# First feed-forward stage of a conditioned block chain: earlier statistics and row norms, two transpose banks, condition steps in another PSUM bank

### What does this kernel compute?

```python
# block L0; t is cond_1024 (16 x 256); ada_w is 256 x 1536
emb = jnp.dot(jax.nn.silu(t), ada_w) + ada_b
shift_msa, scale_msa, gate_msa, shift_mlp, scale_mlp, gate_mlp = jnp.split(emb, 6, axis=-1)
norm = _ln(x) * (1.0 + scale_msa[:, None]) + shift_msa[:, None]
h = jax.nn.gelu(jnp.dot(norm, ssm_w1) + ssm_b1, approximate=False)   # 256 -> 256
x = x + gate_msa[:, None] * (jnp.dot(h, ssm_w2) + ssm_b2)            # 256 -> 256
norm2 = _ln(x) * (1.0 + scale_mlp[:, None]) + shift_mlp[:, None]     # stage 1 starts here, 256 -> 512 -> 256
...
# blocks L1, L2, L3 (attention and feed-forward stages) each take such a product of the condition
```

### Which lines change?

Stage 0 gets a body of its own for each engine. VectorE normalises the rows of group `g + 3` ahead of the transposed low half of each chunk, and takes the statistics of group `g + 4` after both chunks; the condition step's VectorE part moves from behind the first chunk to the end of the body. Transposes alternate between both row banks. The condition steps use `bank[3]`, and the hidden chunks of this stage turn over three banks instead of four. The load of the gates is issued one body earlier.

```diff
@@ -197,7 +197,7 @@
         bank += [s_banks[:, i, :] for i in range(2)]
         bank += [ctx.enter_context(nc.psum_tensor(f"bank{i}", [P, 512], F32)) for i in range(4, 8)]
         T_BANKS = [bank[7], bank[6]]
-        C_BANK = bank[6]
+        C_BANK = bank[3]
 
         def w_tiles(p):
 
...
@@ -388,21 +388,13 @@
                 return T_BANKS[0] if early(b, 1) else PROJ[1]
             if p == L1_ATTN + 1 and early(b, GB):
                 return PROJ[j]
-            return T_BANKS[0] if lone_bank(p, b) else T_BANKS[j]
-
-        def lone_bank(p, b):
-
-            return p == 0 and not early(b, 2 * GB) or p == 1 and early(b, 2 * GB)
+            return T_BANKS[j]
 
         def ln_transpose(pe, p, b, j):
             u = p * BATCH + b
             pe.wait_ge(ln_xn, u + 1)
-            if not early(u, 1):
-                lone = lone_bank(p, b) or p == 1 and early(b, 2 * GB + 1)
-                if lone or not early(u, GB):
-                    pe.wait_ge(ln_lo, u if lone else u + 1 - sets(p, b))
-            if p == 1 and isinstance(b, int) and b == 2 * GB + 1:
-                pe.wait_ge(c_done, len(STEPS))
+            if not early(u, GB):
+                pe.wait_ge(ln_lo, u + 1 - sets(p, b))
             T = t_bank(p, b, j)
             for c in range(DC):
                 for k in range(TPB):
...
@@ -594,15 +586,28 @@
         def ring(p, i, c):
             return (chunks(p) * i + c) % HRING
 
+        def u_bank(p, g, i, c):
+
+            r = ring(p, i, c)
+            return U_BANKS[chunk_no(p, g, c) % 3 if p == 0 else (1, 2, 0, 3)[r] if p == 1 else r]
+
+        def wait_u_bank(pe, p, g, c):
+
+            n = chunk_no(p, g, c)
+            depth = HRING - 1 if n < CHUNK_BASE[1] + HRING - 1 else HRING
+            if n == CHUNK_BASE[1] + HRING - 1:
+                pe.wait_ge(c_done, len(STEPS))
+            elif not early(n, depth):
+                pe.wait_ge(h_lo, n + 1 - depth)
+
         def ff_hidden(pe, p, g, i, c):
             w1, _ = w_tiles(p)
             n = chunk_no(p, g, c)
             if c == 0:
                 pe.wait_ge(ln_lo, p * BATCH + GB * g + GB)
-            if not early(n, HRING):
-                pe.wait_ge(h_lo, n + 1 - HRING)
+            wait_u_bank(pe, p, g, c)
             for k in range(DC):
-                last = split3(pe, U_BANKS[ring(p, i, c)][:, :], [w[:, k, c * P:(c + 1) * P] for w in w1],
+                last = split3(pe, u_bank(p, g, i, c)[:, :], [w[:, k, c * P:(c + 1) * P] for w in w1],
                               [m[:, k, :] for m in nT[i]], k == 0, k == DC - 1)
             last.then_inc(u_mm, 1)
 
...
@@ -787,8 +793,6 @@
                             ln_unit(name, eng, *u)
                         if nxt and not (first and p == L1_ATTN + 1 and c < HRING - LOOK):
                             ff_hidden(eng, *nxt)
-                        if p == 0:
-                            cond_tensor(eng, C * g + c)
                         if ends and c == C - 2:
                             head_unit(name, eng, p + 1, 0)
                         ff_output(eng, p, g, i, c)
...
@@ -870,24 +865,111 @@
                 if name == "sync":
                     if g == 0:
                         weights_load(eng, p + 1, 0)
-                    for j in range(GB):
-                        if not early(GROUP_BASE[p] + g, 2):
-                            eng.wait_ge(x_new, GB * (GROUP_BASE[p] + g - 1))
-                        if p == 0 and g == 0 and j == 0:
-                            eng.wait_ge(c_stored, 16 * STORED[0])
-                        eng.dma_start(gates[:, GB * i + j, :],
-                                      gate_scratch[p, bass.ds(GB * g + j, 1), :].to_broadcast([P, 2 * D])
-                                      ).then_inc(gate_loaded[GB * i + j], 16)
+                    gate_rows(eng, p, g, i)
                     for s in loads_of(p, g):
                         weights_load(eng, p + 1, s)
-                    if p == 0:
-                        cond_sync(eng, g)
                     if p == L3_FF:
                         if prev:
                             x_store(eng, p, g - 1)
                         if left == 0:
                             x_store(eng, p, g)
             return body
+
+        def gate_rows(sp, p, g, i):
+
+            for j in range(GB):
+                if not early(GROUP_BASE[p] + g, 2):
+                    sp.wait_ge(x_new, GB * (GROUP_BASE[p] + g - 1))
+                if p == 0 and g == 0 and j == 0:
+                    sp.wait_ge(c_stored, 16 * STORED[0])
+                sp.dma_start(gates[:, GB * i + j, :],
+                             gate_scratch[p, bass.ds(GB * g + j, 1), :].to_broadcast([P, 2 * D])
+                             ).then_inc(gate_loaded[GB * i + j], 16)
+
+        def xb_add(pool, p, g, i):
+
+            for j in range(GB):
+                pool.wait_ge(gate_loaded[GB * i + j], gate_count(p, g, i))
+                if not early(GROUP_BASE[p] + g, 1):
+                    pool.wait_ge(x_new, GB * (GROUP_BASE[p] + g))
+                pool.tensor_tensor(rows_of(xb[:, j, :]), rows_of(xs(GB * g + j)), gate_row(i, j, 1),
+                                   ALU.add).then_inc(xb_ready, 1)
+
+        def units_of(p, g):
+
+            pn, gn = at(p, g)
+            return [(pn, GB * gn + j, j) for j in range(GB)]
+
+        def first_tensor(pe, g):
+
+            for c in range(2):
+                ln_unit("tensor", pe, *at(0, g + 2), g % 2, c)
+                if g == GROUPS - 1 and c == 0:
+                    pe.wait_ge(w_lo, SLICE_BASE[2])
+                ff_hidden(pe, *at(0, g + 1), (g + 1) % 2, c)
+                cond_tensor(pe, 2 * g + c)
+                ff_output(pe, 0, g, g % 2, c)
+
+        def first_scalar(act, g):
+
+            for c in range(2):
+                ln_unit("scalar", act, *at(0, g + 2), g % 2, c)
+                ff_activate(act, *at(0, g + 1), (g + 1) % 2, c)
+
+        def first_vector(dve, g):
+
+            if g:
+                ff_take(dve, 0, g - 1, 1 - g % 2)
+            for c in range(2):
+                if g:
+                    ln_norm(dve, *units_of(0, g + 3)[c])
+                ln_unit("vector", dve, *at(0, g + 2), g % 2, c)
+                if g == 0 and c == 0:
+                    dve.wait_ge(x_rest, 16)
+                    for n in units_of(0, 3):
+                        ln_stats(dve, *n)
+                ff_rest(dve, *at(0, g + 1), (g + 1) % 2, c)
+                for at_c, s in slices_of(0, g):
+                    if at_c == c:
+                        weights_hi(dve, 1, s)
+                if c == 0 and g == GROUPS - 1:
+                    cond_vector(dve, 2 * g)
+            if g == 0:
+                for n in units_of(0, 3):
+                    ln_norm(dve, *n)
+            if g < GROUPS - 1:
+                for n in units_of(0, g + 4):
+                    ln_stats(dve, *n)
+                cond_vector(dve, 2 * g)
+            else:
+                cond_vector(dve, 2 * g + 1)
+
+        def first_gpsimd(pool, g):
+
+            if g:
+                ff_add(pool, 0, g - 1)
+            else:
+                pool_norms(pool, units_of(0, 3))
+            for at_c, s in slices_of(0, g):
+                if at_c == 0:
+                    weights_lo(pool, 1, s)
+            xb_add(pool, 0, g, g % 2)
+            for at_c, s in slices_of(0, g):
+                if at_c:
+                    weights_lo(pool, 1, s)
+            if g < GROUPS - 1:
+                pool_norms(pool, units_of(0, g + 4))
+
+        def first_sync(sp, g):
+
+            if g == 0:
+                gate_rows(sp, 0, 0, 0)
+                weights_load(sp, 1, 0)
+            if g < GROUPS - 1:
+                gate_rows(sp, 0, g + 1, (g + 1) % 2)
+            for s in loads_of(0, g):
+                weights_load(sp, 1, s)
+            cond_sync(sp, g)
 
         def x_store(sp, p, g):
             for j in range(GB):
...
@@ -927,8 +1009,10 @@
             if p and not chained(p):
                 ff_start(name, eng, p)
             if p == 0:
+                first = {"tensor": first_tensor, "scalar": first_scalar, "vector": first_vector,
+                         "gpsimd": first_gpsimd, "sync": first_sync}[name]
                 for g in range(GROUPS):
-                    body(eng, p, g, g % 2, GROUPS - 1 - g)
+                    first(eng, g)
                 return
             for g in range(2):
                 body(eng, p, g, g, GROUPS - 1 - g)
```

More of the change, by code:

```diff
@@ L615, in ff_activate @@
             at = BIAS_AT[p] + c
-            for dst in (hh[r], U_BANKS[r]):
-                last = act.activation(dst[:, :], U_BANKS[r][:, :], ACTF[p], bias=vecs[:, at:at + 1])
+            U = u_bank(p, g, i, c)
+            for dst in (hh[r], U):
+                last = act.activation(dst[:, :], U[:, :], ACTF[p], bias=vecs[:, at:at + 1])
             last.then_inc(h_act, 1)
@@ L622, in ff_rest @@
             dve.wait_ge(h_act, n + 1)
```

(8 more changed lines are left out.)

### What did one profiled run look like?

One profiled execution on the slowest core, in us unless ns is written; L12 is line 12 of the kernel. 1 busy time (PEld: TensorE's weight loads), 2 busy tenths in 40 slices (PEclk: granted clock), 3 DMA queues, 4 the chain that ended last, 5 costly groups with the idle time before them and its releaser, 6 DMA issues. The chain is left out here.

```text
span 1699.0 us, 38092 instructions
## 1 busy us (share of the span) xinstructions
PE 1624.1 (96%) x13632; PEld 1496.1 (88%) x13632; DVE 1245.6 (73%) x2705; ACT 1183.1 (70%) x2942; POOL 940.8 (55%) x1139
## 2 busy tenths in 40 slices
PE   6889998999999999999999899999999999989997
PEld 5677878999999999999999789998888799979997
DVE  5766757888888888888888655656887778854442
ACT  4444657888888888888888655566676577756663
POOL 2645755666666666666666523333556578832222
PEclk9879999999999999999999999999999999989999
DMA  6422310000000000000000011111112112211111
GB/s 211 133 91 77 87 48 11 11 11 11 8 6 9 12 11 11 11 11 11 11 11 11 17 32 32 32 32 33 50 50 68 40 29 48 48 44 51 38 39 50
DMA packets 111486, 65.72 MB, mean 39 GB/s; under 512 B 81690, under 2 KB 93124, under 8 KB 111300
## 3 DMA queue, kind: packets, MB, share of 16 engines
q1 hardware_dynamic: 111048, 63.24, 13.8%
q10 hardware_dynamic: 252, 0.06, 0.0%
HBM read 58.82 MB, written 4.46 MB: 37 GB/s over the span
## 5 line engine op out<-in xcount | busy, mean ns | idle before, releaser
L1106 POOL TENSOR_TENSOR prob<-prob,rinv 128x512 f32<-128x512 f32 x254 | 259.3, 1042 | 51.6 <-DVE rinv L1087 51.6
L1078 ACT ACTIVATE prob<-s_banks,nmax 128x256 f32<-128x256 f32 x512 | 236.3, 476 | 6.9 <-DVE nmax L1068 6.9
L279 PE MATMUL bank<-WBhi,hl 128*128 128x256 f32 x768 | 218.2, 284 | 6.5 <-DVE upd L654 4.6
L280 PE MATMUL bank<-WBlo,hh 128*128 128x256 f32 x768 | 216.8, 282 | 0.0
L281 PE MATMUL bank<-WBhi,hh 128*128 128x256 f32 x768 | 214.7, 280 | 0.0
L617 ACT ACTIVATE hh<-bank,vecs 128x512 fp32r<-128x512 f32 x120 | 83.0, 691 | 154.1 <-PE bank L281 154.0
L1068 DVE TENSOR_REDUCE nmax<-s_banks 128x4 f32<-128x1024 f32 x128 | 156.4, 1222 | 43.4 <-issue 41.2
L1137 ACT ACTIVATE pthi<-bank 128x512 fp32r<-128x512 f32 x256 | 139.1, 596 | 69.7 <-PE bank L1127 69.3
L279 PE MATMUL bank<-aThi,WAlo 128*128 128x256 f32 x576 | 175.3, 304 | 1.8 <-DVE vv L1040 1.8
L422 ACT ACTIVATE nThi<-bank,mod 128x256 fp32r<-128x256 f32 x192 | 110.7, 577 | 90.3 <-issue 77.8
L1142 DVE TENSOR_TENSOR ptlo<-bank,pthi 128x512 fp32r<-128x512 f32 x256 | 164.9, 686 | 4.4 <-ACT pthi L1137 0.5
(11 more groups left out here) (189 smaller groups left out, 5761.2 us busy)
## 6 DMA issues: line engine op xcount, KB each, us to landing
gates<-gate_scratch SPq DMA_DIRECT2D x96, 256.0 KB, 3.6
agate<-gate_scratch SPq DMA_DIRECT2D x32, 256.0 KB, 3.5
stage<-in_L_cond_W SPq DMA_DIRECT2D x64, 64.0 KB, 2.1
out<-x SPq DMA_DIRECT2D x16, 256.0 KB, 2.2
adaw<-in_L_cond_Wc SPq DMA_DIRECT2D x4, 768.0 KB, 4.8
stage<-in_L_cond_W_qkv SPq DMA_DIRECT2D x8, 384.0 KB, 3.4
x<-in_x SPq DMA_DIRECT2D x1, 2560.0 KB, 14.6
stage<-in_L_cond_ff_w SPq DMA_DIRECT2D x32, 64.0 KB, 2.1
```

The lines of the kernel that those rows point to most:

```text
L279: pe.matmul(dst, lhs[1], rhs[0], start=start, stop=False, skip_group_check=True)
L280: pe.matmul(dst, lhs[0], rhs[1], start=False, stop=False, skip_group_check=True)
L1078: last = act.activation(prob[h % 4][:, q, :], SB_[h % 2][:, q * SEQ:(q + 1) * SEQ], ACT.Exp, bias=of_head(nmax, h)[:, q:q + 1], accum_out= ...
L1106: pool.tensor_tensor(prob[h % 4][:, :, :], prob[h % 4][:, :, :], scale, ALU.mult).then_inc(prob_ready, 1)
```

### What were the times without the change?

| what | value |
|---|---|
| time, median of three runs | 1694.21 us |
| span of the profiled execution | 1699.0 us |
| mean granted TensorE clock over the span | 0.980 |
| TensorE busy over the span | 1624.1 us (96%) |
| VectorE busy over the span | 1245.6 us (73%) |
| ScalarE, GpSimd busy over the span | 1183.1 us, 940.8 us |
| VectorE takes the output of groups 0 to 7 at | 44.45, 56.93, 70.74, 81.65, 97.31, 108.52, 124.30, 138.47 us |

### What happened to the run time?

New time over old: 1.006, so slower.

The changed kernel takes 1702.7 us (median of 17 runs, 1698.5 to 1708.38), the kernel before, measured beside it, 1692.5 us (17 runs, 1682.96 to 1701.68). The ratio is 1.006 with a 95% interval of 1.0042 to 1.0079: the change makes the kernel slower by about 10 us. The profiled execution of the changed kernel took 1706.6 us, that of before 1699.0 us. Both are slow ones of their kind, timed at 1708.38 us (the slowest of the 17) and at 1701.33 us. So a difference of a few us between these two profiles can be scatter, and the medians decide. Over all executions of the changed kernel the granted clock of the whole span is 0.980 in the mean (17 executions), over those of the kernel before in the two series of experiments 0.985 and 0.985 (24 and 23).

The account below looks back on a forecast made before the run. Stage 0 was taken as bound by a loop through TensorE, ScalarE and VectorE, no engine full. Seven bodies falling from 94.0 us to between 73 and 84, nearer 84, gave 1684 us, 8 times in 10 between 1673 and 1696.

Parts of the forecast that it names:

- the prediction's own sum: Stage 0, seven bodies from first to last take: 94.0 us before; 73 us at full clock, 84 with half the slow stretches left.
- 11 less 4 plus 3: Stage 0 body at full clock: 11 us loses 2.0 and 2.0, gains about 3, and becomes some 10.2 us.
- TensorE waited for the row norms: Stage 0 loop: norms take up to 2.64 us for four, the transpose behind waited 3.02 us; the change takes them off.
- the condition step closes the loop in their place: Stage 0 body end: VectorE's 0.66 us part stands behind two units' statistics, so TensorE pauses about 2.3 us per body.
- the clock would fall less often: Stage 0: TensorE's pause of about 2.3 us is less than 3.02, so the clock falls less often but not never.
- about half of the slow stretches: Stage 0: with about half of them left, bodies take 12 us, seven take 84 us, a gain of 10 us.
- its strongest other side: Condition-step pause lowers the clock in every body: seven bodies take 110 us, the kernel 1710 us; slower given 0.06.
- a body at full clock would take about 10.2 us: Stage 0 loop: a body falls from 11 to some 10.2 us at full clock with the norms moved off.
- nothing has to be priced for the banks, the gates and the statistics: Stage 0: the gates' earlier load, two row banks and three hidden banks were priced at nothing.

### Why was the prediction wrong?

The prediction was 1684 us, a gain. The kernel became slower by 10 us (1702.7 against 1692.5 us, ratio 1.006, 1.0042 to 1.0079).

The main cause is the VectorE part of the condition step (a product of the condition for a later stage, which TensorE makes once a body and VectorE finishes). The change moved it from behind the first chunk's low half to the end of the body, behind the statistics of two units. With this part alone put back, the changed kernel took 1696.85 us, ratio 1.0013 (0.9994 to 1.0031) to the kernel before. With both this part and the norms put back it took 1695.57 us, and with only the norms put back 1709.55 us. The kernel before with this part alone moved to the end took 1698.55 us, 6.6 us more than before. So the late part cost 14.0 us beside late norms (1709.55 against 1695.57) and 5.9 beside early ones (1702.7 against 1696.85). The early norms gave back 6.9 us (1709.55 against 1702.7) only where the part was late.

In the prediction's own sum the seven bodies from the first take to the last were to fall from 94 to 84 us. In the profiled execution they took 95.5: the first five fell from 64.1 to 61.3 us, and the last two rose from 30.0 to 34.2. (The sum itself is a little loose: 11 less 4 plus 3 is 10.0 and not 10.2, and 1684 us is its gain of 10 and not one between 10 and 21.)

Step by step:

- **That TensorE waited for the row norms, and that taking them off the loop ends this wait: right.** In the profile it shrank from 13.6 us in the stage to 4.4 us. That ending it shortens the body was not shown: with the condition step's part back in place, late norms made transposes wait 18.1 us and early norms 2.1, and the times were the same.
- **That the condition step closes the loop in their place, with a pause of about 2.3 us a body: right in kind, somewhat high.** The trace shows seven pauses of 1.26 to 2.67 us, 12.7 us in sum. The gain of the first step was thereby more than spent: 13.6 us of waits for norms became 4.4 + 12.7 = 17.1 us.
- **That the clock would fall less often because such a pause is shorter than 3.02 us: wrong, and this is the step on which the forecast of a gain failed.** The prediction wanted about half of the slow stretches gone. Between the first and the last take the clock fell four times before and four times after, and over all executions the mean granted clock of the whole span went from 0.985 to 0.980. All four falls came 1.1 to 1.3 us into a condition step of 16-column matmuls that stood right behind a pause, of 2.67, 2.14, 1.82 and 1.88 us. The last two brought the lower level for about 10.2 us each: the 32 narrow matmuls took 5.95 and 5.89 us, and the output and hidden products behind them ran at that level too. With the VectorE part put back there was no pause at the condition steps, and the second of these two took 3.65 us; the clock fell behind it even so, for about 3.4 us. (The first ran at a lower level that had begun behind another wait.) The other kind of condition step, four matmuls of 256 columns, had pauses of 1.48 and 1.47 us ahead of it and kept the full clock. The prediction gave the case of a clock brought down by these pauses as its strongest other side, and gave a slower kernel 0.06; that case came true in four of the seven bodies.
- **That a body at full clock would take about 10.2 us: too low for this kernel.** Two bodies of the changed kernel ran without a fall of the clock until their end and took 10.96 us (78.13 to 89.09) and 10.62 us (102.26 to 112.88), as long as such bodies before (10.91 and 11.21). VectorE was busy 9.90 of the 10 us from 80 to 90. The term that was mis-sized is the norms, read as at most 2.64 us for four (in the kernel before four already took 3.33 us, at 53.41): they moved off TensorE's path, but to a place right behind the take, which also releases GpSimd's additions. A unit's norm took 2.24 us beside them and 0.73 without. With GpSimd's additions held back behind the norms, and the condition step's part put back, two bodies took 9.49 and 9.95 us, though others waited elsewhere. The "GPSIMD Engine Reference" of the Trainium skill (section 8, Key points) says that GpSimd shares its SBUF interfaces with VectorE and contends with VectorE instructions in a 2-port perf mode or with two SBUF inputs. The trace agrees as far as it goes: the norm ended at 92.53 us and the additions at 92.38. In which mode the norms ran, it doesn't show.
- **That nothing has to be priced for the banks, the gates and the statistics: right within the interval.** With the condition step's part and the norms put back, so that only these three were left of the change, the ratio was 1.0013 (0.9988 to 1.0038); a cost of up to 6 us isn't excluded.

Where did the expected gain go? Not all of it to the condition step. With that put back the kernel was still no faster than before, and early and late norms took the same time (1696.85 and 1695.57 us). With early norms VectorE was busy 41.18 of 44 us in the middle of the stage, and hidden products waited 10.7 us for the transposed low half in place of transposes for norms. Bodies at full clock or nearly so took 10.6 to 11.2 us with early norms and 10.6 to 10.7 with late ones. When GpSimd's additions were also held back until the norms were done, a norm fell to 0.73 us and that wait to 0.8 us. But GpSimd then freed the weights' staging buffer later, output products waited 14.6 us for the take, and the kernel took 1695.51 us. Each time the wait changed its place.

How the 6 us of the late part divide between the pauses and the lower clock isn't settled, but the clocks of all executions give a bound. (1 - granted clock) x span is the time at full clock that TensorE loses. In the mean it is 33.4 us for the changed kernel (17 executions), 30.4 with the part put back (12), 25.5 for the kernel before (24). As an estimate from these, the clock makes out at most 3 of the 6 us, and at most 8 of the 10 us of the whole change, each give or take some 2 us; at most, since a lower clock costs nothing while the engine waits. With the part alone moved in the kernel before it is 31.1 us against 24.8. Single executions scatter: the profiled one of that last kernel had a span of 1693.7 us against a median of 1698.55, one pause ahead of a condition step (2.3 us) and not the lower clock of the changed kernel. It is the times that prove the cause; the pauses, and where the clock falls, come from one trace of each kernel, and are a reading. No run keeps the pauses and takes the narrow matmuls from behind them.

### What carries over to other kernels?

Before taking work off the loop that sets the pace, list what will be the last thing in a body afterwards, and who waits for it: a small instruction of 0.66 us moved behind 1.9 us of statistics cost 14.0 us beside late norms, and the early norms gave back 6.9. A wait that is removed isn't a gain until the time says so: without the late part, early norms took 16 us of waits from the transposes and nothing from the time. Don't let matmuls with few columns come right behind a pause, since in the changed kernel the clock fell within them each time, behind pauses of 1.82 to 2.67 us. And check what the instruction ahead of a moved one releases on GpSimd, as the moved one then runs beside it.

### What did the runs show of the hardware that wasn't expected?

- In the changed kernel pauses of 1.82 and 1.88 us, followed by 32 matmuls of 128x16, were followed by a fall of the granted clock from 1.00 to 0.50, and so were pauses of 2.67 and 2.14 us followed by 16 of them. These matmuls count as busy in the trace (2.00 of 2.00 us from 114 to 116). After pauses of 1.47 and 1.48 us followed by four matmuls of 128x256 the clock stayed at 1.00. In the kernel with the condition step's part put back it stayed at 1.00 after 2.48 us, where six matmuls of 512 columns stood between the pause and the 16 narrow matmuls.
- The clock also fell with no pause ahead: in that kernel at about 124.6 us, right behind 32 matmuls of 128x16 and with TensorE busy from 103 us on. It was back after about 3.4 us, against 10.2 us where the pause stood ahead of them.
- "TensorE: Matmul & The Clock Gate" of the Trainium skill (section "A second HAM failure mode: psum-queue depth-cycling") tells of a kernel whose frequent short idle times between groups of matmuls make the clock go back and forth between its levels. This trace agrees: with pauses of at most 2.67 us the clock of the changed kernel went down and up four times between the first and the last take.
- Two row norms of 128x256 took 0.73 us alone and up to 2.61 us beside GpSimd's additions of 128x512 in the changed kernel (2.89 with the condition step's part put back). Norms that began at 90.29 us ended at 92.53, the additions that began at 89.84 us at 92.38.
